# Attention and experts on eight cores: full array tiles for the scores, own rows loaded apart, two output banks, new orders on all engines, and four probability tiles split by GpSimd

## The diff under test

Scores: keys lie in k_high and k_low, each with 128 partitions (both 64-row halves hold the same heads' keys); q_parts holds a head's high part in one half of the partitions and its low part in the other. A score is q_parts x k_high and q_parts x k_low, over 128 rows, and a product of mask_pick and mask_rows for the diagonal block. The unsplit pv uses both halves of values, bitcast to f32. Own rows (x_own) are loaded first, and normalized as a third set of rows (index 2), from which q is projected for both halves; before, q came from the hT of all rows. q rows are not doubled, so qT has 4 transposes instead of 8. O has two banks, X four buffers (two double, two single), and the orders name the buffer of each stage behind "@". UNSPLIT shrinks from six pairs to one, (1, 0); for the four pairs in SPLIT_BY_POOL ScalarE copies the turned tile to P_whole and GpSimd makes P_high and P_low. The warm stages hold 17 matmuls instead of 56, all before scores/0/0. The arrays are laid out by partition on the host, so a partition's bytes lie together; the rotary tables have 96 columns instead of 128; loads are spread over SP and ScalarE, wmod late. mod/1, gates, scale and the first half's expert stages move back in the orders; GpSimd's mix/0 comes last in its order.

The core of the diff:

```diff
-UNSPLIT = {(2, 1), (3, 2), (6, 2), (7, 1), (7, 2), (7, 3)}
-def turned_until(j):
-    return N_TURNED[j, j] + 1
+UNSPLIT = {(1, 0)}
+SPLIT_BY_POOL = {(3, 0), (4, 4), (6, 6), (7, 3)}
+KEYS_BY_POOL = {1}
+QUERIES_BY_POOL = {(1, 0), (1, 1)}
+OWN_ROWS = 2
+MIX_BY_POOL = {0}
+ORDERS = {
+    "pe": """
+        warm/0/10@3 mod/0@1 xT/2@3 warm/1/2@2 q/0/0@0 q/1/0@3 warm/2/2@2 q/0/1@3 warm/3/1@2 xT/0@1 qT/0/0@2
+        warm/4/1@0 kv/0@3 q/1/1@0 qT/0/1@1 warm/5/1@0 kT/0@0 qT/1/0@2 xT/1@1 scores/0/0@0 scores/1/0@1 kv/1@2
+        mod/1@3 scores/2/0@0 turn/0/0@2 qT/1/1@3 scores/2/1@1 pv/0/0 kT/1@2 scores/3/0@0 turn/1/0@3 scores/3/1@1
+        turn/1/1@3 pv/1/0 scores/4/0@0 turn/2/0@2 pv/1/1 scores/4/1@1 turn/2/1@3 scores/4/2@0 pv/2/0 scores/4/3@1
+        gates@2 scores/5/0@0 turn/2/2@2 turn/3/0@3 scores/5/1@1 pv/2/1 turn/3/1@2 scores/5/2@0 turn/3/2@3 pv/2/2
+        scores/5/3@1 pv/3/0 scores/6/0@0 turn/3/3@2 turn/4/0@3 scores/6/1@1 pv/3/1 pv/3/2 turn/4/1@2 pv/3/3
+        turn/4/2@0 turn/4/3@3 scores/6/2@1 turn/4/4@2 pv/4/0 pv/4/1 scores/6/3@0 turn/5/0@3 scores/7/0@1 pv/4/2
+        pv/4/3 turn/5/1@2 turn/5/2@3 scores/7/1@0 pv/4/4 turn/5/3@2 pv/5/0 scores/7/2@1 wo/0@3 scores/7/3@0
+        turn/5/4@2 turn/5/5@3 pv/5/1 pv/5/2 pv/5/3 turn/6/0@1 pv/5/4 turn/6/1@3 turn/6/2@0 pv/5/5 turn/6/3@1 pv/6/0
+        pv/6/1 turn/6/4@0 turn/6/5@3 turn/6/6@1 pv/6/2 pv/6/3 pv/6/4 turn/7/0@0 turn/7/1@2 turn/7/2@1 pv/6/5
+        turn/7/3@3 pv/6/6 turn/7/4@2 pv/7/0 turn/7/5@3 pv/7/1 turn/7/6@0 pv/7/2 turn/7/7@1 pv/7/3 pv/7/4 pv/7/5
+        norm2T/0@0 pv/7/6 pv/7/7 router/0@0 expert/0@1 wo/1@3 combT/0@0 bias/0@1 norm2T/1@3 router/1@3 expert/1@0
+        combT/1@2 bias/1@2""",
+    "act": """
+        silu hT/2 qraw/1/0 hT/0 mask qhigh/0/0 qraw/1/1 vhigh/0 qhigh/0/1 khigh/0 qhigh/1/0 hT/1 exp/0/0 kvraw/1
+        exp/1/0 split/0/0 qhigh/1/1 exp/2/0 exp/2/1 khigh/1 o/0 split/1/0 exp/3/0 split/1/1 exp/3/1 exp/4/0
+        split/2/0 o/1 exp/4/1 exp/4/2 split/2/1 gates exp/4/3 split/2/2 split/3/0 exp/5/0 exp/5/1 split/3/1 vhigh/1
+        exp/5/2 split/3/2 o/2 exp/5/3 split/3/3 exp/6/0 split/4/0 exp/6/1 split/4/1 split/4/2 split/4/3 o/3 exp/6/2
+        split/4/4 split/5/0 exp/6/3 split/5/1 exp/7/0 split/5/2 o/4 exp/7/1 split/5/3 exp/7/2 split/5/4 split/5/5
+        exp/7/3 split/6/0 split/6/1 split/6/2 split/6/3 split/6/4 split/6/5 o/5 split/6/6 split/7/0 split/7/1
+        split/7/2 split/7/3 o/6 split/7/4 split/7/5 split/7/6 split/7/7 h2T/0 o/7 top/0 combT/0 expert/0 h2T/1 top/1
+        combT/1""",
+    "dve": """
+        stats/2 silu normed/2 mod/0 stats/0 qrope/0/0 qadd/0/0 normed/0 qrope/0/1 stats/1 qadd/0/1 krope/0 kadd/0
+        qlow/0/0 qlow/0/1 klow/0 qlow/1/0 max/0/0 vlow/0 max/1/0 recip/0/0 mod/1 max/2/0 plow/0/0 recip/1/0 max/2/1
+        qlow/1/1 recip/2/0 max/3/0 recip/2/1 klow/1 max/3/1 recip/3/0 plow/1/1 max/4/0 o/0 recip/3/1 max/4/1
+        plow/2/0 max/4/2 recip/4/0 recip/4/1 max/4/3 recip/4/2 plow/2/1 max/5/0 plow/2/2 max/5/1 o/1 max/5/2
+        recip/4/3 plow/3/1 recip/5/0 recip/5/1 max/5/3 plow/3/2 max/6/0 plow/3/3 max/6/1 recip/5/2 plow/4/0 o/2
+        recip/5/3 plow/4/1 recip/6/0 plow/4/2 max/6/2 plow/4/3 o/3 max/6/3 plow/5/0 recip/6/1 recip/6/2 max/7/0
+        plow/5/1 max/7/1 plow/5/2 o/4 recip/6/3 plow/5/3 recip/7/0 max/7/2 recip/7/1 wo/0 max/7/3 plow/5/4 plow/5/5
+        plow/6/0 recip/7/2 plow/6/1 recip/7/3 plow/6/2 plow/6/3 plow/6/4 plow/6/5 o/5 plow/7/0 plow/7/1 plow/7/2
+        normed2/0 plow/7/4 plow/7/5 plow/7/6 plow/7/7 o/6 o/7 top/0 weights/0 wo/1 normed2/1 mix/0 top/1 weights/1
+        mix/1""",
+    "pool": """
+        consts rstd/2 rstd/0 qrope/1/0 rstd/1 normed/1 qrope/1/1 norm/0/0 krope/1 norm/1/0 norm/2/0 norm/2/1
+        norm/3/0 norm/3/1 norm/4/0 norm/4/1 norm/4/2 psplit/3/0 norm/4/3 norm/5/0 scale/0 norm/5/1 norm/5/2 vlow/1
+        norm/5/3 norm/6/0 psplit/4/4 norm/6/1 norm/6/2 norm/6/3 norm/7/0 norm/7/1 rstd2/0 norm/7/2 norm/7/3
+        psplit/6/6 psplit/7/3 scale/1 rstd2/1 mix/0""",
+}
+DMAS = [
+    ("sp", "xo"), ("act", "first"), ("sp", "x0"), ("act", "wq0"), ("sp", "rope_q"), ("sp", "rope_k0"), ("act",
+    "wq1"), ("act", "small"), ("sp", "x1"), ("sp", "rope_k1"), ("sp", "mod1"), ("sp", "wo"), ("sp", "we"),
+    ("sp", "eb")]
+BUFFERS = 4
+FILLS = {"expert": 2, "warm": 0}
+def parsed(text):
+    out = []
+    for word in text.split():
+        word, _, buffer = word.partition("@")
+        name, *numbers = word.split("/")
+        out.append(((name, *map(int, numbers)), int(buffer) if buffer else None))
...
+                    for g in range(j // SLOTS + 1):
+                        wait_taken(pe, ("kT", g))
+                    pe.wait_ge(mask_ready, 1)
                 to, filled = take(("scores", j, m))
-                high, low = (a[:].rearrange("p j t -> p (j t)") for a in (k_both, k_high))
+                high, low = (a[:].rearrange("p j t -> p (j t)") for a in (k_high, k_low))
                 parts = []
                 for quad, base in places(j, m):
-                    queries = slice(quad * T, (quad + 1) * T)
-                    for c0 in range(0, (j + 1) * T, BANK):
-                        c1 = min(c0 + BANK, (j + 1) * T)
-                        parts.append((base + c0, base + c1, q_high[:, j, queries], high[:, c0:c1]))
-                    for c0 in range(0, j * T, BANK):
-                        c1 = min(c0 + BANK, j * T)
-                        parts.append((base + c0, base + c1, q_low[0:DH, j, queries], low[0:DH, c0:c1]))
-                    parts.append((base + j * T, base + (j + 1) * T, q_low[:, j, queries], low[:, j * T:(j + 1) * T]))
+                    queries = q_parts[:, place, quad * T:(quad + 1) * T]
+                    for keys in (high, low):
+                        for c0 in range(0, (j + 1) * T, BANK):
+                            c1 = min(c0 + BANK, (j + 1) * T)
+                            parts.append((base + c0, base + c1, queries, keys[:, c0:c1]))
+                    parts.append((base + j * T, base + (j + 1) * T, mask_pick[:].rearrange("p h t -> p (h t)"), mask_rows[:]))
                 banks = [part[0] // BANK for part in parts]
                 for n, (c0, c1, stationary, moving) in enumerate(parts):
                     last = nc.tensor.matmul(to[:, c0:c1], stationary, moving, start=banks[n] not in banks[:n],
@@ -413,31 +391,37 @@
                 last.then_inc(filled, 1)
             def pv(j, kb):
-                n = N_TURNED[j, kb]
-                if kb == 0 and PLACE[j] >= 1:
-                    pe.wait_ge(o_taken, PLACE[j])
-                if kb == 0 and first_of_tile(j):
-                    pe.wait_ge(values_split, j // OWN_BLOCKS + 1)
+                n, o = N_TURNED[j, kb], O[PLACE[j] % 2]
+                if kb == 0 and PLACE[j] >= 2:
+                    pe.wait_ge(o_taken, PLACE[j] - 1)
+                if kb % SLOTS == 0 and kb // SLOTS in KEYS_BY_POOL:
+                    pe.wait_ge(values_split[kb // SLOTS], 1)
+                elif kb % SLOTS == 0:
+                    wait_taken(pe, ("kv", kb // SLOTS))
+                both = values[:, kb].rearrange("p s d -> p (s d)")
                 if (j, kb) in UNSPLIT:
                     wait_taken(pe, ("turn", j, kb))
-                    nc.tensor.matmul(O[0:DH, :], values_whole[:, kb, :], P_whole[n % RING][:], start=False, stop=False).then_inc(products, 1)
+                    nc.tensor.matmul(o[:], both.bitcast(f32), P_whole[n % RING][:], start=(kb == 0), stop=(kb == j)).then_inc(products, 1)
                     return
-                pe.wait_ge(probs_high, splits_until(n))
-                nc.tensor.matmul(O[:], values[:, kb].rearrange("p s d -> p (s d)"), P_high[n % RING][:], start=(kb == 0), stop=False)
-                wait_taken(pe, ("turn", j, kb))
-                nc.tensor.matmul(O[:], values[:, kb].rearrange("p s d -> p (s d)"), P_low[n % RING][:], start=False, stop=(kb == j))\
-                    .then_inc(products, 1)
+                if (j, kb) in SPLIT_BY_POOL:
+                    pe.wait_ge(pool_high, count_until(n, split_by_pool))
+                else:
+                    pe.wait_ge(probs_high, count_until(n, split_here))
+                nc.tensor.matmul(o[:], both, P_high[n % RING][:], start=(kb == 0), stop=False)
+                if (j, kb) in SPLIT_BY_POOL:
+                    pe.wait_ge(pool_low, count_until(n, split_by_pool))
...
+                    to, filled = take(stage)
+                    nc.tensor.matmul(to[:, 0:BANK], hT[:, OWN_ROWS, u * T:(u + 1) * T], wq_sb[:, h * BANK:(h + 1) * BANK],
                                      start=True, stop=True).then_inc(filled, 1)
                 elif name == "qT":
-                    _, u, g = stage
-                    wait_q_sum(pe, u, g)
-                    to, filled = take(stage)
-                    for i in range(PAIRS):
+                    _, u, h = stage
+                    pe.wait_ge(q_sum[u][h], 1)
+                    to, filled = take(stage)
```

(58 more changed lines are left out.)

801 lines of the change are left out of this document (377 added, 424 removed).

## What the kernel has to compute

```python
sa, ca, ga, sb, cb, gb = chunks of silu(c) @ wmod          # per batch
h = layernorm(x) * (1 + ca) + sa
q, k, v = h @ Wq, *split(h @ Wkv)                            # rotary on q and k
attn = softmax(causal(q @ k.T * 64 ** -0.5))
x = x + ga * ((attn @ v) @ Wo)
h = layernorm(x) * (1 + cb) + sb
comb = top-2 weights of softmax(h @ gate_w.T)
x = x + gb * sum_e comb[e] * (h @ expert_w[e].T + expert_b[e])
```

## Baseline

| | |
|---|---|
| time, median of 3 runs | 137.64 us (137.08 to 137.91) |
| span of the profiled execution, slowest core | 134.5 us |
| spans of the 8 cores | 129.8 to 134.5 us |
| TensorE busy | 116.6 us (87%), 532 matmuls |
| VectorE busy | 79.5 us (59%) |
| ScalarE busy | 71.0 us (53%) |
| GpSimd busy | 68.4 us (51%) |
| mean granted TensorE clock, this core | 0.903 |

### One profiled run, no edit

One profiled execution on the slowest core, in us unless ns is written; L12 is line 12 of the kernel. 1 busy time (PEld: TensorE's weight loads), 2 busy tenths in 40 slices (PEclk: granted clock), 3 DMA queues, 4 the chain that ended last, 5 costly groups with the idle time before them and its releaser, 6 DMA issues.

```text
span 134.5 us, 1648 instructions; the slowest of 8 cores (129.8 to 134.5 us)
## 1 busy us (share of the span) xinstructions
PE 116.6 (87%) x532; PEld 79.7 (59%) x532; DVE 79.5 (59%) x187; ACT 71.0 (53%) x148; POOL 68.4 (51%) x56
## 2 busy tenths in 40 slices
...
DMA packets 4921, 3.67 MB, mean 27 GB/s; under 512 B 392, under 2 KB 4272, under 8 KB 4912
## 3 DMA queue, kind: packets, MB, share of 16 engines
...
## 4 chain that ended last, share of the span: by engine, by line
PE 54%; issue 12%; DVE 11%; POOL 6%; DMA 5%; ACT 4%; SPq 4%; POOLq 0%; DVEq 0%; ACTq 0%
PE X L411 20%; PE X L507 8%; PE X L438 7%; DMA wmod_sb<-wmod_dram 5%; PE X L488 4%; PE O L426 4%; PE O L428 3%; POOL P L1013 3%; ACT P L579 3%; DVE k_rows L788 2%; SPq L363 2%; POOL y_all L1003 2%; DVE max_neg L723 2%; PE O L423 1%; PE X L496 1%
## 5 line engine op out<-in xcount | busy, mean ns | idle before, releaser
L1013 POOL TENSOR_TENSOR P<-P,recips 128x1024 f32<-128x1024 f32 (+4 forms) x23 | 34.8, 1522 | 28.7 <-DVE recips L828 28.6
L723 DVE TENSOR_REDUCE max_neg<-X 128x1 f32<-128x640 f32 (+7 forms) x23 | 22.7, 986 | 15.2 <-PE X L411 14.9
L579 ACT ACTIVATE P<-X,max_neg 128x128 f32<-128x128 f32 (+7 forms) x32 | 23.6, 742 | 9.6 <-DVE max_neg L723 9.4
L655 ACT CAST P_high<-X 128x512 fp32r<-128x512 f32 x30 | 17.5, 586 | 14.4 <-PE X L507 11.3
L833 DVE TENSOR_TENSOR P_low<-X,P_high 128x512 fp32r<-128x512 f32 x30 | 20.0, 681 | 7.7 <-ACT P_high L655 7.5
L507 PE MATMUL X<-first_sb,P 128*128 128x128 f32 x144 | 22.8, 290 | 0.2 <-ACT P_whole L653 0.2
L438 PE MATMUL X<-ones_r 128*128 128x512 f32 x56 | 21.7, 539 | 1.5 <-POOL ones_r L1029 1.5
L411 PE MATMUL X<-k_high,q_low 64*128 64x512 f32 (+4 forms) x72 | 22.7, 370 | 0.0
L507 PEld LDWEIGHTS X<-first_sb,P 128*128 128x128 f32 x144 | 17.2, 148 | 5.7 <-DVE P_low L833 2.2
L411 PEld LDWEIGHTS X<-k_high,q_low 64*128 64x128 f32 (+1 forms) x72 | 12.7, 189 | 12.7 <-issue 11.4
L438 PEld LDWEIGHTS X<-ones_r 128*128 128x128 f32 x56 | 14.0, 261 | 5.4 <-POOL ones_r L1029 1.5
...
## 6 DMA issues: line engine op xcount, KB each, us to landing
...
```

The costliest lines, as they stand in the source:

```text
L579: last = nc.scalar.activation(P[:, at, quad, 0:width], from_[:, base:base + width], ACT.Exp, bias=max_neg[:, at, quad:quad + 1], accum_out ...
L655: nc.scalar.copy(P_high[n % RING][:], from_[:]).then_inc(probs_high, 1)
L723: nc.vector.tensor_reduce(to, chunks, AX.X, ALU.max, negate=True).then_inc(max_ready, 1)
L1013: nc.gpsimd.tensor_tensor(P[:, at, q0:q1, 0:width], P[:, at, q0:q1, 0:width], recips[:, at, q0:q1].unsqueeze(2).to_broadcast([T, q1 - q0, ...
```

## A guess before measuring

TensorE was taken to bound C and D, a dependence chain A and B, latency E. Stages 23 + 15 + 38 + 17.4 + 15.4 = 108.8 us, plus 3.1 around the span, gave 112 us; forecast 105 to 116, stated range 105 to 121.

## Measured

The changed kernel takes **111.28 us** (median of 4 runs, 109.89 to 111.94) against 137.69 us (137.08 to 137.91) for the kernel before on the same chip. The ratio is 0.803, with a 95% interval of 0.786 to 0.819. On another chip it took 112.16 us (8 runs), ratio 0.812 (0.805 to 0.819). Some executions of both kernels are slower on the cores of one die, at a lower granted clock; the ratios and their intervals leave these out, the medians do not.

A forecast was written before the change was run, and what follows sets the result against it.

The forecast's parts named there:

- Scores: TensorE's score jobs (L411): about 0.47 us excess each where array tiles change; full tiles gain 8 us.
- C: Stage from scores/4/0 to the last scores: 45.1 us becomes 38, with VectorE as the bound; ends 34 and 45.
- 33 / 0.86: VectorE's 33 us of work in C, divided by its busy share beside a never-idle TensorE, gives 38 us.
- D: Stage from the last scores to the last pv: 18.1 us becomes 17.4, set by TensorE's turns and pv.
- The four splits by GpSimd: Copy and subtraction for four probability tiles on GpSimd: 1.9 to 2.5 us each, 2.3 taken, 9 us together.
- A: Stage up to the first scores: 31.1 us becomes 23, with mod/1 later and own rows first; ends 20 and 26.
- B: Stage from first scores to scores/4/0: 26.2 us becomes 15, from work done earlier; removing 28 fillers gives nothing; ends 12, 20.
- the second bank: Two output banks remove the next block's first pv wait for o; taken as small, counted as nothing.
- E: Tail after the last pv: 14.0 us becomes 15.4, as GpSimd's mix/0 blocks VectorE's normed2/1 for 1.4.
- rival 5: Whole kernel slower than before: fewer fillers, clock stays low, 158 us; decides once 26 us are lost; chance 0.03.
- The balance that isn't reached: Four engines in fixed orders wait for each other in C: C 43, B 18, total 120 us; chance 0.24.
- That the excess stays: The excess of L411 isn't due to tiles and remains: total 117 us; chance 0.06.

The follow-up runs named there:

- run 1: Changed kernel with the mask product of each score job on 64 rows instead of 128: 124.14 us.
- run 2: Kernel before with full tiles alone; its orders, fillers, single output bank and split tiles stay: 125.57 us.
- run 6: Changed kernel with all four SPLIT_BY_POOL tiles split by VectorE instead of GpSimd: 114.02 us.
- run 4: Changed kernel with mod/1 put back ahead of q/0/0 in TensorE's order, and moved likewise in VectorE's: 115.50 us.
- Run 7: Changed kernel with GpSimd's rope products of block 0 (q sums) held until VectorE's normed/0 has ended: 111.58 us.
- run 3: Kernel before without its 28 filler matmuls between the first scores and scores/4/0: 136.98 us against 137.14.
- run 9: Changed kernel with one output bank, and the o steps earlier in ScalarE's and VectorE's orders: 127.03 us.
- run 8: Changed kernel with GpSimd's mix of tile 0 held until VectorE's normed2/1 has ended: 109.70 us.
- run 12: Changed kernel with both GpSimd waits: rope products of block 0 until normed/0 has ended, mix of tile 0 until normed2/1 has: 108.87 us.
- run 10: Changed kernel with five filler products of 512 columns in TensorE's idle time ahead of bias/0: 112.19 us.
- run 5: The changed kernel again, unedited, as reference on another chip: 112.16 us.

## Review

### Why the prediction was right in sum, and where it was not

**Scores: size right per job, short in effect.** 1.03 was predicted for block 7, 1.07 measured. That the excess is due to tile changes is shown by run 1. In C, at equal clock, full tiles gave 3.9 us (4.8 taken, run 2). The term missing from my sum is the clock: with it the tiles alone gave 11.6 us of time, where I had counted 8 (28 x 0.3 and 4 x 0.1 are 8.8).

**C: 38 predicted, 32.4 measured; the step that failed is 33 / 0.86.** VectorE's groups in C of the changed kernel:

```profile
L681 DVE TENSOR_REDUCE max_neg<-X 128x1 f32<-128x640 f32 (+4 forms) x16 | 16.3, 1021 | 2.5 <-PE X L389 2.2
L791 DVE TENSOR_TENSOR P_low<-X,P_high 128x512 fp32r<-128x512 f32 x15 | 10.2, 682 | 0.9 <-ACT P_high L622 0.8
L799 DVE TENSOR_TENSOR oT<-O,o_low 64x256 f32<-64x256 f32 x10 | 4.1, 412 | 0.1
L786 DVE RECIPROCAL recips<-sums 128x1 f32<-128x1 f32 (+1 forms) x16 | 2.2, 154 | 0.1
```

With 0.3 for x_own these durations sum to 33.1, the 33 of the prediction. But an instruction starts before the one ahead has ended, so they fill only 29.6 us of busy time. The share 0.86 of the earlier trace rows is one of busy time; applied to durations it counts the overlap twice. 29.6 / 0.86 is 34.4. The share itself came to 0.91, and that is the other 2 us. TensorE was busy for 32.04 of 32.4, so "VectorE becomes the bound" fails too: 2.4 us more of it, half in C and half in D (run 6), lengthened C by 1.0 and D by 1.6.

**The four splits by GpSimd**: 0.61 + 1.29 = 1.9 us each, the lower bound (I took 2.3). Run 6 shows all four together worth 1.9 us of time.

```profile
86.41 0.61 POOL L938 CAST P_high<-P_whole 128x512 fp32r<-128x512 f32 x1 [1.33 <-ACT P_whole L624]
87.10 1.29 POOL L940 TENSOR_TENSOR P_low<-P_whole,P_high 128x512 fp32r<-128x512 f32 x1
```

**A: 23 predicted, 25.7 measured.** Moving mod/1 is worth 3.3 to 4.2 us (run 4), shown. The own rows landed at 3.9 us (5 taken), VectorE was busy for 18.1 us (13.9 taken), and 3.7 were left for waits (4 taken); so the step that failed is VectorE's work. My sum took away 2.2 us of blocked VectorE in k_rows and put nothing in its place; the block moved to normed/0 and lasts 4.17. Its 3 us are about the miss of 2.7, within the 20 to 26. Run 7 took 2 to 3 us off the first scores of most cores, but not off the time.

**B: 15 predicted, 15.9 measured.** Of the 0.9, 0.6 is the clock: six cores of the same profile kept it in B and took 15.3 us; the slowest had 0.89. "They covered waits, so that alone gives nothing" was right as a number and short as a reason: the 28 fillers also held the clock up (run 3). The new orders kept it without them on most cores; full tiles have a part in that (runs 1 and 2).

**D: 17.4 predicted, 17.2 measured.** "I count nothing" for the second bank was the wrong reading: it held for the orders before, but in the new ones a single bank costs 15 us (run 9). The sum escaped the error because it had no such wait in it.

**E: 15.4 predicted, 17.8 measured.** The block of normed2/1 was 1.56 us (1.4 taken), as said, and run 8 takes it back. The term left out is the clock: 0.92 in the tail before, 0.70 now, and expert/1 takes 3.76 instead of 1.96 us. It falls behind two idle stretches of TensorE, 1.39 us ahead of bias/0 and the 1.59 of the block. With the second closed, 8 of 16 cores keep it (runs 8 and 12), so the block is a part of the cause and not all of it; filling the first changed nothing (run 10). My sum had the clock only in rival 5, as a loss of 26 us or more.

One of my own signs of being wrong came true: half clock for over 10 us behind 30. On the slowest core it lasts from 98.6 us to the end, 10.4 us. It cost 1.8 us in expert/1 and not the 26 us or more of rival 5, as TensorE is busy for only 5.6 us of it.

**The rivals.** The balance that isn't reached (120) did not come: TensorE idled for 0.4 us in C, and GpSimd's wait for reciprocals fell from 28.6 to 11.1 us. That the excess stays (117) is excluded by the job of 1.07 us and by run 1. The clock as a loss exists, at 3 to 5 us instead of 46: 3.2 in B on the cores that lose it (run 5), 1.8 in expert/1.
